# Latent attention: query parts of the own tiles added on GpSimd in the second half of each pair

### Which function is being tuned?

```python
q_big = einsum('bshk,hkq->bshq', (x_norm @ Wq.T).reshape(B, S, H, K), w_kc_q)   # 192 per head
q_big = q_big * cos_q + rotate_half(q_big) * sin_q
q_r   = einsum('bshq,hqr->bhsr', q_big, W_qr)
k_r   = einsum('bld,hdr->bhlr', kv_r, W_kr)
attn  = softmax(einsum('bhsr,bhlr->bhsl', q_r, k_r))
ctx_c = einsum('bhsl,bld->bhsd', attn, kv_r)
out  += einsum('bhsd,hkd->bhsk', ctx_c, w_kc_kv) @ Wo.T
```

### What was edited?

In the second half of each pair (tokens 512 to 1023), for the two own tiles only, the sine product is written to the partitions of the opposite half, in two operations of 64 partitions. The cosine product follows in one of 128 partitions. GpSimd adds the sine part to the cosine part in place, and `scored_own` multiplies the sum once. In the first half the two own tiles keep two VectorE operations each and four products in `scored_own`. So that both tiles of a head hold whole halves, the channels are laid out anew: `fold` writes each head's 192 columns with two matmuls instead of one, the table load becomes seven loads, and `turned_weights` takes eight evictions instead of five.

```diff
         self.wkv, self.wo = sb("wkv", [P, 2, CTX]), sb("wo", [P, 2, DIM])
-        self.tab = sb("tab", [P, 2, 3, SEQ])
+        self.tab = sb("tab", [P, 2, 2, SEQ])
         self.w_a, self.w_k, self.w_n, self.tab_in = (c.counter("mp_wa"), c.counter("mp_wk"), c.counter("mp_wn"),
...
         self.load_n(sp, 0)
-        sp.dma_start(self.tab[:, :, :, :], self.io["rope_q"]).then_inc(self.tab_in.sem, 16)
+        for tile, (to, rows, source) in ((0, (0, 64, (0, 0))), (0, (64, 32, (0, 96))), (0, (96, 32, (1, 0))),
+                                         (1, (0, 32, (0, 64))), (1, (32, 32, (1, 32))),
+                                         (1, (64, 32, (0, 64))), (1, (96, 32, (1, 32)))):
+            k, first = source
+            sp.dma_start(self.tab[to:to + rows, :, tile, :], self.io["rope_q"][first:first + rows, :, k, :])\
+                .then_inc(self.tab_in.sem, 16)
 
...
         wrT, wkrT = sb("wrT", [P, 6, P]), sb("wkrT", [P, 2 * CTX])
-        wr = sb("wr", [P, 2, 2, 3, R])
+        wr = sb("wr", [P, 2, 6, R])
         mp = sb("mp", [P, 2, 2, DT, 2 * DCQ], F32R)
...
         xp_hi, xp_lo = c.counter("at_in3"), c.counter("at_in4")
-        zeroed, tern = c.counter("at_m5"), c.counter("at_m4")
+        zeroed, tern, whole = c.counter("at_m5"), c.counter("at_m4"), c.counter("at_m6")
         w_a, w_k, w_n, tab_in = c.mla.w_a, c.mla.w_k, c.mla.w_n, c.mla.tab_in
...
 
-        EV = 5
+        EV = 8
         TILE_ORDER = (1, 0, 2)
-        WR_SLOTS = ((0, 2), (1, 4), (5, 3))
+        OWN_SLOTS, SHARED_SLOTS, MOVED_SLOTS = (0, 3), (1, 2), (4, 5)
+        OWN_TILES = (0, 2)
+        OWN = P // 2
         QB_BANKS = (0, 1, 2, 3, 0, 1)
...
 
-            return 16 * p + 8 * (k // 3) + (0, 4, 6)[k % 3]
+            return 18 * p + (0, 8, 18)[k // 3] + (0, 4, 6 + k // 3)[k % 3]
 
...
                 CHUNK = DT * FFN // PAIRS
+
+                def own_tile(p, h):
+                    pool.wait_ge(rope.sem, rotated(p, 5 + h))
+                    turned_part = qcs[:, 1, OWN_TILES[h], 1, :]
+                    plain = qcs[:, 1, OWN_TILES[h], 0, :]
+                    pool.tensor_tensor(plain, plain, turned_part, ALU.add).then_inc(whole.sem, 1)
+
                 for p in range(PAIRS):
+                    own_tile(p, 0)
+                    own_tile(p, 1)
                     pool.wait_ge(stt.sem, 4 * p + 2)
...
                         return
-                    for cs in range(2):
+                    if half == 0:
                         dve.tensor_tensor(
-                            qcs[:, half, tile, cs, :].rearrange("p (b q) -> p b q", q=SEQ),
+                            qcs[:, half, tile, 1, :].rearrange("p (b q) -> p b q", q=SEQ),
                             c.ps[:, QB_BANKS[k], :].rearrange("p (b q) -> p b q", q=SEQ),
-                            tab[:, cs, tile, :].unsqueeze(1).broadcast_to([P, 2, SEQ]), ALU.mult)\
+                            tab[:, 1, 0, :].unsqueeze(1).broadcast_to([P, 2, SEQ]), ALU.mult)\
                             .then_inc(rope.sem, 1)
+                    for part in range(2 * half):
+                        dve.tensor_tensor(
+                            qcs[rows(1 - part), half, tile, 1, :].rearrange("p (b q) -> p b q", q=SEQ),
+                            c.ps[rows(part), QB_BANKS[k], :].rearrange("p (b q) -> p b q", q=SEQ),
+                            tab[rows(part), 1, 0, :].unsqueeze(1).broadcast_to([R, 2, SEQ]), ALU.mult)\
+                            .then_inc(rope.sem, 1)
+                    dve.tensor_tensor(
+                        qcs[:, half, tile, 0, :].rearrange("p (b q) -> p b q", q=SEQ),
+                        c.ps[:, QB_BANKS[k], :].rearrange("p (b q) -> p b q", q=SEQ),
+                        tab[:, 0, 0, :].unsqueeze(1).broadcast_to([P, 2, SEQ]), ALU.mult)\
+                        .then_inc(rope.sem, 1)
 
...
                     dve.wait_ge(absorbed.sem, p + 1)
-                    dve.tensor_scalar(wr[:, p % 2, :, :, :].rearrange("p j t n -> p (j t n)"),
+                    dve.tensor_scalar(wr[:, p % 2, :, :].rearrange("p t n -> p (t n)"),
                                       c.ps[:, bank, 0:6 * R], 1.0, None, ALU.mult).then_inc(wr_done.sem, 1)
...
                 x_rest(3)
-                dve.wait_ge(tab_in.sem, 16)
+                dve.wait_ge(tab_in.sem, 16 * 7)
                 dve.wait_ge(kv_step.sem, 3)
...
                     dst = wrT[:, :, :].rearrange("p t n -> p (t n)")
-                    act.activation(dst.rearrange("p (k n) -> p k n", n=DCQ)[:, 0:4:3, :],
-                                   ps[:, 0:2 * DCQ].rearrange("p (h n) -> p h n", h=2), ACT.Copy)\
-                        .then_inc(turned_ev.sem, 1)
-                    act.activation(dst[:, DCQ:DCQ + 448].rearrange("p (h n) -> p h n", h=2)[:, :, 0:160],
-                                   ps[:, 32:352].rearrange("p (h n) -> p h n", h=2), ACT.Copy).then_inc(turned_ev.sem, 1)
-                    act.activation(dst[:, 352:416].rearrange("p (h n) -> p h n", h=2),
-                                   ps[:, 0:2 * DCQ].rearrange("p (k n) -> p k n", n=32)[:, 0:12:11, :], ACT.Copy)\
-                        .then_inc(turned_ev.sem, 1)
+                    turned_in = ps[:, 0:2 * DCQ].rearrange("p (h s n) -> p h s n", h=2, s=2)
+                    act.activation(dst[:, 0:4 * P].rearrange("p (k s n) -> p k s n", k=4, s=2)[:, 0:4:3, :, :],
+                                   turned_in[:, :, :, 0:OWN], ACT.Copy).then_inc(turned_ev.sem, 1)
+                    act.activation(dst[:, P:P + 2 * DCQ].rearrange("p (h n) -> p h n", h=2)[:, :, 0:R]
+                                   .rearrange("p h (s n) -> p h s n", s=2),
+                                   turned_in[:, :, :, OWN:], ACT.Copy).then_inc(turned_ev.sem, 1)
+                    moved = dst[:, 4 * P:6 * P].rearrange("p (h s n) -> p h s n", h=2, s=2)
+                    for k in range(2):
+                        act.activation(moved[:, :, 1 - k, :], turned_in[:, :, k, 0:OWN], ACT.Copy)\
+                            .then_inc(turned_ev.sem, 1)
+                    swapped = dst[:, DCQ:DCQ + P].rearrange("p (h s n) -> p h s n", h=2, s=2)
+                    for k in range(2):
+                        act.activation(swapped[:, :, 1 - k, :], turned_in[:, :, k, OWN:], ACT.Copy)\
+                            .then_inc(turned_ev.sem, 1)
                     for h in range(2):
...
                         for h in range(2):
-                            mm = pe.matmul(c.ps[:, 6 + dt, h * DCQ:(h + 1) * DCQ], wq2[:, h, dt * P:(dt + 1) * P],
-                                           wkq[:, h, :], start=True, stop=True)
+                            by_half = wkq[:, h, :].rearrange("p (s n) -> p s n", s=2)
+                            own, shared = ((0, P), (P, DCQ)) if h == 0 else ((DCQ + R, 2 * DCQ), (DCQ, DCQ + R))
+                            for (a, b), part in ((own, by_half[:, :, 0:OWN]), (shared, by_half[:, :, OWN:])):
+                                mm = pe.matmul(c.ps[:, 6 + dt, a:b], wq2[:, h, dt * P:(dt + 1) * P], part,
+                                               start=True, stop=True)
                     mm.then_inc(folded.sem, 1)
...
                         pe.wait_ge(mp_lo.sem, p + 1)
-                    for j in range(2):
-                        for tile in range(3):
-                            h = (0, j, 1)[tile]
-                            mm = pe.matmul(c.ps[:, bank, (3 * j + tile) * R:(3 * j + tile + 1) * R],
-                                           wrT[:, WR_SLOTS[tile][j], :], wkrT[:, rows(h)],
-                                           start=True, stop=True)
+                    for slot in range(6):
+                        mm = pe.matmul(c.ps[:, bank, slot * R:(slot + 1) * R], wrT[:, slot, :], wkrT[:, rows((0, 0, 1, 1, 0, 1)[slot])],
+                                       start=True, stop=True)
                     mm.then_inc(absorbed.sem, 1)
...
                     for h in range(2):
-                        pe.matmul(c.ps[rows(h), 4 + half, :], wr[:, p % 2, h, 1, :], qcs[:, half, 1, h, :],
+                        pe.matmul(c.ps[rows(h), 4 + half, :], wr[:, p % 2, SHARED_SLOTS[h], :], qcs[:, half, 1, h, :],
                                   start=True, stop=False, skip_group_check=True)
...
                 def scored_own(p, half):
-                    pe.wait_ge(rope.sem, rotated(p, 3 * half + 3))
-                    for cs in range(2):
-                        for h, tile in ((0, 0), (1, 2)):
-                            mm = pe.matmul(c.ps[rows(h), 4 + half, :], wr[:, p % 2, cs, tile, :],
-                                           qcs[:, half, tile, cs, :], start=False, stop=(cs == 1),
+                    if half == 0:
+                        pe.wait_ge(rope.sem, rotated(p, 3))
+                    else:
+                        pe.wait_ge(whole.sem, whole.at(2 * p + 2))
+                    for cs in range(2 - half):
+                        for h in range(2):
```

(4 more changed lines are left out.)

### Where does the old version spend its time?

One profiled execution on the slowest core, in us unless ns is written; L12 is line 12 of the kernel. 1 busy time (PEld: TensorE's weight loads), 2 busy tenths in 40 slices (PEclk: granted clock), 3 DMA queues, 4 the chain that ended last, 5 costly groups with the idle time before them and its releaser, 6 DMA issues. The chain is left out here.

```text
span 821.1 us, 13308 instructions
## 1 busy us (share of the span) xinstructions
PE 720.4 (88%) x4814; PEld 460.3 (56%) x4826; DVE 582.1 (71%) x1117; ACT 426.0 (52%) x888; POOL 198.3 (24%) x298
## 2 busy tenths in 40 slices
PE   5999979999999999999746569999399999769997
PEld 3555656666666666666422436566244444358886
DVE  5678578686767768677589845675569999575666
ACT  5558734544636354552659554554357676433332
POOL 2413010303123030302317124220121111351350
PEclk9999999999999999999979679999759999959999
DMA  4624422111202111110052015210111333303111
GB/s 124 187 82 141 141 67 68 48 45 33 76 14 64 30 48 43 35 43 8 20 157 50 9 37 163 80 41 2 30 31 33 75 79 81 98 2 105 52 52 51
DMA packets 49760, 52.24 MB, mean 64 GB/s; under 512 B 10116, under 2 KB 40388, under 8 KB 49588
## 3 DMA queue, kind: packets, MB, share of 16 engines
q1 hardware_dynamic: 49062, 51.06, 23.1%
q10 hardware_dynamic: 634, 0.33, 0.2%
HBM read 26.58 MB, written 2.04 MB: 35 GB/s over the span
## 5 line engine op out<-in xcount | busy, mean ns | idle before, releaser
L427 DVE TENSOR_REDUCE a_nm<-ps 128x2 f32<-128x512 f32 (+1 forms) x112 | 75.4, 688 | 28.2 <-PE ps L723 18.1
L2499 DVE TENSOR_REDUCE x_nm<-ps 128x2 f32<-128x512 f32 x128 | 84.9, 687 | 12.4 <-PE ps L2640 10.1
L2584 ACT ACTIVATE x_pt<-ps 128x1024 f32<-128x1024 f32 x64 | 62.5, 1022 | 34.5 <-PE ps L2668 33.8
L1535 PE MATMUL ps<-m_xp,m_mp 128*128 128x512 f32 x288 | 75.6, 398 | 1.0 <-DVE m_wr L1227 1.0
L1406 ACT ACTIVATE m_junk<-ps,m_nm 128x256 bf16<-128x256 f32 x128 | 58.7, 483 | 25.5 <-DVE m_nm L1244 25.5
L1191 POOL TENSOR_SCALAR fw<-fw,finv 128x256 f32<-128x256 f32 x24 | 11.6, 485 | 223.2 <-PE ps L1613 223.2
L2640 PE MATMUL ps<-kx,a_qs 96*128 96x256 bf16 x256 | 53.1, 296 | 8.1 <-DMA a_qs<-a_ks 6.5
L1535 PEld LDWEIGHTS ps<-m_xp,m_mp 128*128 128x128 f32 x288 | 50.7, 188 | 15.5 <-issue 6.2
L3068 PE MATMUL ps<-x_xp,x_wp 128*128 128x512 f32 x216 | 54.4, 402 | 0.0
L1207 DVE TENSOR_TENSOR m_qcs<-ps,mw_tab 64x512 f32<-64x512 f32 x64 | 44.1, 689 | 7.5 <-PE ps L1535 4.3
L1214 DVE TENSOR_TENSOR m_qcs<-ps,mw_tab 128x512 f32<-128x512 f32 x64 | 41.2, 685 | 7.4 <-PE ps L1535 7.1
(11 more groups left out here) (306 smaller groups left out, 1671.1 us busy)
## 6 DMA issues: line engine op xcount, KB each, us to landing
a_qs<-a_parts SPq DMA_DIRECT2D x48, 128.0 KB
a_ks<-a_parts SPq DMA_DIRECT2D x48, 128.0 KB
m_q<-m_qs SPq DMA_DIRECT2D x32, 128.0 KB
x_gb<-scr_g SPq DMA_DIRECT2D x8, 512.0 KB, 3.7
fw<-in_f_w SPq DMA_DIRECT2D x12, 256.0 KB
a_qs<-a_ks SPq DMA_DIRECT2D x48, 64.0 KB
mw_wq<-in_m_wq SPq DMA_DIRECT2D x8, 256.0 KB, 2.8
mw_wo<-in_m_wo SPq DMA_DIRECT2D x8, 256.0 KB, 2.8
```

Source lines behind the costliest of these rows:

```text
L427: dve.tensor_reduce(dst, src, AX.X, ALU.max, negate=True).then_inc(mx_done.sem, 1)
L1535: mm = pe.matmul(c.ps[:, QB_BANKS[k], :], mp[:, p % 2, w, dt, tile * P:(tile + 1) * P], xp[:, x, dt, half_cols(half)], start=((dt, w, x) = ...
L2499: dve.tensor_reduce(nm[:, n % ITEMS, QT * u:QT * u + QT], c.ps[:, u % 2, :].rearrange("p (t k) -> p t k", t=QT), AX.X, ALU.max, negate=Tru ...
L2584: act.activation(pt[:, n % 2, kt, :], c.ps[:, 2 + 2 * kt:4 + 2 * kt, :].rearrange("p b n -> p (b n)"), ACT.Exp, scale=SCALE).then_inc(exp_ ...
```

### How fast was the old version?

| what | before |
|---|---|
| median of three runs | 823.05 us |
| the profiled execution | 822.91 us |
| its span | 821.1 us |
| busy share of the span: TensorE / VectorE / ScalarE / GpSimd | 88% / 71% / 52% / 24% |
| in the 30 us from 270 to 300: TensorE / VectorE / ScalarE / GpSimd busy | 28.84 / 23.02 / 15.06 / 4.35 us |
| granted TensorE clock in that stretch | 1.00 |
| VectorE's wait for TensorE ahead of `add` (L1274), 200 to 390 us | 8.5 us in 6 waits |
| GpSimd's sum of two 128x512 f32 tiles in SBUF (L1184) | 1.3 us |

### Did it help?

The edit cost 0.9% of the run time.

The changed kernel takes 831.63 us, the median of four runs (830.01 to 832.24), beside 823.6 us before (822.82 to 825.66). The ratio is 1.009 with a 95% interval from 1.0073 to 1.0107: slower by 7.4 us, or 6.0 to 8.8 us, by this ratio of the two groups of runs (the medians lie 8.0 us apart).

A forecast was written before the change was run, and what follows sets the result against it. TensorE bounds most of a pair, but VectorE and ScalarE pace the chain from first row maxima to exponentials. There 0.7 us for each of eight pairs is 5.6 us, giving 828.2 us, range 822.5 to 832.0.

The forecast's parts named there:

- the shorter own products: After the first scores: TensorE gains about 0.95 us a pair, lost because it waits for ScalarE there anyway.
- the split fold: Folding of weights on TensorE: sixteen records for eight give back 0.5 us; ScalarE's high part still precedes the low part.
- the extra operation of k = 4: VectorE's added 0.69 us in the rotation of k = 4 disappears in its 1.4 us wait ahead of the last add.
- the extra operation of k = 5: VectorE's added operation before the folded weights' low part: delays it, maxima and exponentials about 0.7 us in each pair.
- GpSimd's sums: GpSimd adding sine to cosine parts, 1.3 us each: end before the scores ahead of the product do, cost nothing.
- The other side: TensorE, not the chain, sets a pair's length: net 0.45 us gained per pair, 819.5 us; faster by over 0.2% had 0.15.

### Why was the prediction nearly right?

The main cause of the 7.4 us is VectorE's extra operation in the last rotation of each pair (k = 5). It delays the low part of the folded weights, behind which come the maxima, the denominators and the exponentials. With the sine product made in two operations of 64 partitions, and everything else as before, the kernel took 831.83 us beside 824.77; the changed kernel took 831.63 beside 823.6. Point by point:

- That the shorter own products would give nothing: right in its mechanism. With these products alone left out, pairs at full clock took 36.24 to 36.26 us where it had been 36.26 to 36.30. TensorE stood waiting behind them, though for the shifts and low parts that VectorE makes and not for ScalarE itself: 13.3 us in place of 6.1 from 120 to 420 us. What had not been seen is that the granted clock also falls in such a kernel: it was 2.0 us slower, not equal.
- That the split fold costs about 0.5 us of TensorE: 0.43 us. In the changed kernel ScalarE's high part started 5.73 us after the output weight's (282.39 to 288.12), before 5.30 us (277.72 to 283.02). It is hidden under VectorE's delay, as was said: with the fold put back, pairs at full clock stayed at 36.96 us; with the extra operation taken away instead, the fold showed, as 0.42 us for each pair at full clock.
- That the extra operation of k = 4 vanishes in the wait ahead of the last add: right for pairs 1 to 7. With it alone the kernel stood at a ratio of 0.9999 (0.9986 to 1.0013).
- That the extra operation of k = 5 costs 0.7 us in each of eight pairs, 5.6 us in all: the term that was mis-sized. The steady pairs grew by 0.64 to 0.65 us at full clock. But pair 0 has no add, so that both operations are exposed there, and it grew by 1.59 us (by 0.77 us with that of k = 4 alone). The rest behind the last pair's output weight grew by 1.24 us: 0.83 us up to the shift rows, and 0.44 us from these to the first exponential, over a stretch with a halved clock. The stage grew by 7.04 us where 5.6 had been put, so the forecast of 828.2 us lay 3.4 us under the measured 831.63. About 0.5 us of this is the base, 823.05 us when the forecast was made and 823.6 with the later run, and in the two profiled executions 2.2 us lie outside the stage, where the profiles of the other runs scatter by as much. The range up to 832.0 held the median only just: one execution took 832.24.
- That GpSimd's sums cost nothing: right in time, though wrong in that they always end first. TensorE waited 0.62 us for one in pair 0 and 0.61 us in the last pair, ahead of longer waits that would have held it anyway. Without the sums the kernel took 831.45 us.
- The other side, that TensorE sets a pair's length, with 819.5 us: did not happen. TensorE is busy for 88% of the span, but the 0.95 us taken from it in each pair stood in front of a wait and went into its waits. Those for VectorE's low parts and shifts grew by 7.2 us in all from 120 to 420 us when the two products alone were left out, and by 7.9 us in the changed kernel.

### What carries over to other kernels?

Where a value is ready for two conditions at almost the same moment (283.84 and 283.87 us here), a delay of either one is paid (0.68 us of the rotation as 0.65 us a pair, 0.43 us of the fold as 0.42), and a gain in one alone brings nothing: take the later of the delays, not their sum. Before splitting an elementwise operation by partitions, look at its length: half the partitions saved no time, so the split costs a whole operation, which is free in front of a longer wait (k = 4) and costs its length in front of a chain (k = 5). And the first and last round of an interleaved loop lack some of the waits that hide work in the middle; count them apart.

### What did the runs show of the hardware?

Taking work from TensorE made it slower. With two own products of each pair left out, the kernel before took 827.01 us beside 824.77. In the kernel before, the granted clock stayed at 1.00 from 110 to 416 us. In the changed kernel it fell to half four times in the stage. One of these falls, in 4 us stretches (busy us and count of TensorE, its weight loads, VectorE, ScalarE, GpSimd; then the granted clock, the DMA share, GB/s):

```profile
292.00:296.00 4.00, 2.65 (x19) 2.04 (x17) 2.88 (x7) 3.58 (x15) 0.00 (x0) 1.00 0.16 37
296.00:300.00 4.00, 3.72 (x15) 3.52 (x16) 3.37 (x6) 2.68 (x13) 0.00 (x0) 0.57 0.46 111
300.00:304.00 4.00, 4.00 (x25) 2.89 (x25) 1.92 (x5) 3.29 (x10) 2.39 (x3) 1.00 0.26 98
```

Ahead of it TensorE was busy for 2.65 of 4 us. In the kernel before, which kept its clock, the emptiest 4 us of the same pair have 3.02:

```profile
289.00:293.00 4.00, 3.02 (x22) 2.44 (x21) 3.70 (x9) 2.27 (x10) 0.00 (x0) 1.00 0.30 68
```

No single wait was long; those ahead of and at the start of the fall are these:

```profile
294.00 0.36 PE L1610 MATMUL ps<-m_kHH,m_qs 128*128 128x256 f32 x1 [0.34 <-DVE m_qs L1264]
295.46 0.28 PE L1620 MATMUL ps<-ident,m_m 128*16 128x128 f32 x1 [0.74 <-DVE m_m L1285]
296.28 0.43 PE L1610 MATMUL ps<-m_kHH,m_qs 128*128 128x256 f32 x1 [0.55 <-DVE m_qs L1264]
```

Falls of about 3.5 us that ended before the dense work cost a middle pair next to nothing (36.95, 37.08 and 37.10 us beside 36.95). Those of nearly 7 us, seen in four of the experiments, reached on into the dense work and made a pair 1.1 to 1.4 us longer; in the stage's last stretch one cost no more than a short one (26.96 us beside 26.91). The Trainium skill, page "TensorE: Matmul & The Clock Gate", section "A second HAM failure mode: psum-queue depth-cycling", tells of a kernel whose short idle times between groups of matmuls let the clock go back and forth. The falls here agree with it in that no long idle time went ahead: in pairs 1 to 6 no wait of TensorE shortly before or in a fall was over 0.75 us. In pair 0 and at the stage's end there are longer ones, up to 2.0 us. By its section "What's actually happening" the clock knows two levels, 1.2 and 2.4 GHz, and the traces agree: the rows show 0.50 or 1.00, and a value between where the clock changes within the stretch. Why one fall lasts twice as long as another, and why pairs with the same waits keep their clock, these runs don't show.
